# Attention with sums of sizes on ScalarE, no bias matmuls, and a new order of steps

**Trace summary.** One profiled execution on the slowest core, in us unless ns is written; L12 is line 12 of the kernel. 1 busy time (PEld: TensorE's weight loads), 2 busy tenths in 40 slices (PEclk: granted clock), 3 DMA queues, 4 the chain that ended last, 5 costly groups with the idle time before them and its releaser, 6 DMA issues.

```text
span 1607.1 us, 24370 instructions
## 1 busy us (share of the span) xinstructions
PE 1395.7 (87%) x9268; PEld 788.3 (49%) x9268; DVE 1231.8 (77%) x1934; ACT 911.3 (57%) x1956; POOL 320.9 (20%) x326
## 2 busy tenths in 40 slices
PE   4579999999999999976999999999999203999999
PEld 3356666666666666642444444444444101444444
DVE  7657788888898988746888777688899799745641
ACT  2657787777777778755222222799844696321210
POOL 1124444444444444530111111000000000000000
PEclk9879999999999999978999999999999656999999
DMA  5101111111122221101233332577754995544532
GB/s 203 66 20 63 49 63 63 59 61 62 65 78 80 66 80 54 41 34 53 98 123 116 116 119 98 186 248 248 247 178 170 360 339 185 203 136 160 193 132 79
DMA packets 81812, 200.56 MB, mean 125 GB/s; under 512 B 7712, under 2 KB 7712, under 8 KB 78752
## 3 DMA queue, kind: packets, MB, share of 16 engines
q1 hardware_dynamic: 81696, 199.00, 35.4%
HBM read 128.72 MB, written 70.25 MB: 124 GB/s over the span
## 4 chain that ended last, share of the span: by engine, by line
PE 47%; issue 5%; DVE 1%; DMA 1%; ACT 0%; SPq 0%; POOLq 0%; POOL 0%
PE ffn_banks L1117 30%; PE ffn_banks L1135 16%; DMA ffn_ring<-sigs_dram 1%; PE ffn_banks L1093 1%; DVE ffn_wide L1283 0%; DVE ffn_rises L1288 0%; DVE ffn_peaks L1290 0%; DVE ffn_wide L1282 0%; ACT ffn_rest L1175 0%; ACT ffn_ring L1166 0%; DVE ffn_wide L1421 0%; DVE qg L1383 0%; ACT qg L1175 0%; SPq L1002 0%; PE ffn_banks L1123 0%
## 5 line engine op out<-in xcount | busy, mean ns | idle before, releaser
L1117 PE MATMUL ffn_banks<-ffn_wide,ffn_rest 128*128 128x512 f16 x2304 | 506.2, 381 | 10.4 <-DVE ffn_wide L1283 6.1
L1117 PEld LDWEIGHTS ffn_banks<-ffn_wide,ffn_rest 128*128 128x128 f16 x2304 | 226.1, 98 | 281.1 <-issue 17.3
L1135 PE MATMUL ffn_banks<-ffn_rest,ffn_wide 128*128 128x512 f16 x1152 | 251.2, 382 | 97.0 <-DVE ffn_wide L1428 97.0
L609 ACT ACTIVATE qg<-score_banks,neg_max 128x128 f32<-128x128 f32 (+1 forms) x512 | 207.6, 445 | 53.1 <-DVE neg_max L516 53.1
L1135 PEld LDWEIGHTS ffn_banks<-ffn_rest,ffn_wide 128*128 128x128 f16 x1152 | 113.2, 98 | 235.0 <-issue 100.7
L1175 ACT ACTIVATE ffn_rest<-ffn_banks,ffn_row_back 128x1024 f32<-128x1024 f32 x72 | 79.7, 1107 | 157.1 <-PE ffn_banks L1117 147.4
L1254 ACT ACTIVATE ffn_u_steps<-ffn_ring,ffn_scales 128x1024 int16<-128x1024 f32 x48 | 55.0, 1148 | 158.5 <-DMA ffn_ring<-ups_dram 131.2
L413 POOL TENSOR_TENSOR qg<-qg,per_sum 128x512 f32<-128x512 f32 x64 | 70.1, 1095 | 308.5 <-DVE per_sum L520 308.5
L415 POOL TENSOR_TENSOR qg<-qg,per_sum 128x1024 f32<-128x1024 f32 x64 | 121.1, 1892 | 0.0
L609 ACT ACTIVATION_READ_ACCUMULATOR qg<-score_banks,neg_max 128x1 f32 x512 | 118.9, 232 | 0.0
L657 PE MATMUL ring_banks<-xt,attn_hi 128*128 128x256 f16 x512 | 89.6, 277 | 10.3 <-DVE ct L501 6.3
(11 more groups left out here) (184 smaller groups left out, 2701.6 us busy)
## 6 DMA issues: line engine op xcount, KB each, us to landing
ups_dram<-ffn_rest SPq DMA_DIRECT2D x48, 512.0 KB, 3.1
ffn_ring<-ups_dram SPq DMA_DIRECT2D x48, 512.0 KB, 4.1
ffn_wide<-ups_dram SPq DMA_DIRECT2D x17, 1024.0 KB, 8.0
gates_dram<-ffn_rest SPq DMA_DIRECT2D x24, 512.0 KB, 2.7
ffn_ring<-gates_dram SPq DMA_DIRECT2D x24, 512.0 KB, 4.5
ffn_rest<-w_parts_dram SPq DMA_DIRECT2D x36, 256.0 KB, 4.0
x_in<-in_x SPq DMA_DIRECT2D x16, 512.0 KB, 3.7
qg<-in_ctxt SPq DMA_DIRECT2D x16, 512.0 KB, 4.2
```

The lines of the kernel that those rows point to most:

```text
L609: last = act.activation(prob[:, s % 2, h, lo:hi], score_banks[:, h, lo:hi], ACT.Exp, bias=neg_max[:, s % 2, part, h:h + 1], accum_out=row_ ...
L1117: last = pe.matmul(banks[:, pair_of(s), half, :], w[:, m % 2, wp, c, :], xq[:, xp, n, c, :], start=(k == 0), stop=(k == 3 * DC - 1))
L1135: last = pe.matmul(down_banks[:, g % 2, t, :], oq[:, g % 2, op, m, t * P:(t + 1) * P], w_down[:, wp, wk, c], start=(start and k == 0), sto ...
```

**Old kernel.**

- measured, median of 3 (lowest to highest): 1608.95 us (1607.89 to 1610.02)
- profiled execution, its own time / its span: 1608.93 us / 1607.1 us
- TensorE (PE) busy over the span: 1395.7 us, 87%
- VectorE (DVE) / ScalarE (ACT) / GpSimd (POOL) busy: 1231.8 / 911.3 / 320.9 us
- mean granted TensorE clock: 0.946
- 20 to 40 us: PE / DVE / ACT busy of 20 us, clock: 12.70 / 17.47 / 8.25, 0.83
- 40 to 60 us: 11.82 / 16.59 / 14.85, 0.83
- 60 to 80 us: 12.05 / 10.56 / 9.78, 0.83
- 80 to 120 us (of 40 us): 30.83 / 20.72 / 20.30, 0.79
- 200 to 400 us (of 200 us): 186.56 / 176.16 / 158.81, 1.00
- 400 to 600 us (of 200 us): 183.59 / 175.99 / 154.51, 1.00
- 680 to 720 us (of 40 us): 30.07 / 19.28 / 23.08, 0.79
- 760 to 1170 us (of 410 us): 405.73 / 327.40 / 204.60, 1.00
- ScalarE activation of 128x1024 (L1175): 1107 ns
- ScalarE accumulator read (L609): 232 ns

**Task.**

```python
q = (Q @ Wq.T + bq); k = (K @ Wk.T + bk); v = (V @ Wv.T + bv)      # Q = layernorm(x), K = V = ctx
q, k = rope(q), rope(k)
probs = softmax(where(causal, q @ k.T / sqrt(HD), -inf))
x = x + (probs @ v) @ Wo.T + bo
# feed-forward weights: blocks of 32 in 4 bits
s  = maximum(max(abs(wb)) / 7, 1e-12)
wq = clip(round(wb / s), -8, 7) * s
```

**Modification.** The power of two of a tensor is no longer taken from its largest size but from the sum of its sizes: ScalarE sums the absolute values (`accum_out`) and TensorE adds the sums over partitions with matmuls of one column. The spreading products and the `join` steps are gone. The value bias is added when the heads are read from PSUM, so that the bias matmuls and the steps around them are gone. The two rotary products become one operation over a joint table. Rounding of a weight goes through an int16 tile, in one pass less. The context's first set is batch 0 alone. Every engine's list is reordered, and loads of attention weights are halved.

```diff
-JOINS = ((0, 3), (3, 2)) + tuple((4 + n, 1) for n in range(1, 9))
+JOINS = ((0, 3), (3, 2)) + tuple((5 + n, 1) for n in range(9))
+SUM_SCALE = 2.0 ** -17
+HEADROOM = 2.0 ** 4
...
-PE_LINE = ("S0 PT3-1 V1 PV3-1 YT0-2 QK3 S1 PT0 QK0+1 YT1-2 PV0 S2 O0-1 PT1 QK1+1 XT0+2 O1-1 WT PV1 "
-           "S3 PT2 QK2+1 XT1+2 PV2 V0+1")
-ACT_LINE = ("xn2_0-2 xn2_1-2 Vev0 pte3-1 exps0 Vev1 xn0+2 othi3-1 raw3 ytev0-2 pte0 exps1 othi0 cthi0+2 raw0+1 "
-            "cthi1+2 ytev1-2 exps2 pte1 xthi0+2 raw1+1 whi othi1 pte2 exps3 othi2 xthi1+2 xn1+3 raw2+1")
-DVE_LINE = ("otlo2-1 max0 wqb rope2 recip0 ctlo1+1 peak-2 otlo3-1 bn0+3 max1 wqc rope3 recip1 otlo0 max2 x2_0-1 "
-            "rope0+1 bn1+3 xtlo0+2 recip2 x2_1-1 wlo otlo1 max3 ctlo0+2 rope1+1 recip3 wqa+1 xtlo1+2")
-POOL_LINE = "stat2-2 stat+2 norm3-1 norm0 res-1 wdeq norm1 norm2"
+PE_LINE = ("S0 PT3-1 V1 YT0-2 PV3-1 QK3 S1 PT0 QK0+1 PV0 YT1-2 S2 O0-1 PT1 QK1+1 XT0+2 O1-1 WT PV1 S3 PT2 XT1+2 "
+           "QK2+1 V0+1 PV2")
+ACT_LINE = ("xn2_0-2 Vev0 pte3-1 exps0 xn2_1-2 othi3-1 xn0+2 ytev0-2 Vev1 raw3 pte0 exps1 othi0 cthi0+2 cthi1+2 "
+            "raw0+1 ytev1-2 exps2 pte1 xthi0+2 raw1+1 whi othi1 pte2 exps3 xthi1+2 xn1+3 raw2+1 othi2")
+DVE_LINE = ("otlo2-1 max0 rope2 wqb recip0 wqc otlo3-1 ctlo1+1 peak-2 max1 rope3 bn0+3 recip1 bn1+3 otlo0 max2 "
+            "x2_0-1 ctlo0+2 recip2 rope0+1 xtlo0+2 x2_1-1 wlo otlo1 max3 rope1+1 recip3 xtlo1+2 wqa+1")
+POOL_LINE = "stat+2 stat2-2 norm3-1 norm0 wdeq res-1 norm1 norm2"
...
-PE_BEGIN = ("MX0 XT0 XT1 QK0 QK1 S0 QK2 MX1 QK3 XT0+1 XT1+1 S1 V0 V1 MX2 PT0 BIAS S2 PV0 QK0+1 PT1 S3 QK1+1 PV1 "
-            "XT0+2 XT1+2 PT2 QK2+1 PV2 V0+1")
+PE_BEGIN = ("MX0 XT0 XT1 QK0 QK1 S0 MX2 MX1 QK2 V1 S1 XT0+1 XT1+1 QK3 V0 QK0+1 PT0 S2 PV0 PT1 QK1+1 S3 PV1 XT0+2 "
+            "XT1+2 MX3 PT2 QK2+1 V0+1 PV2")
...
+SUM_AT = (("pte", 0), ("pte", 1))
...
 for i, k in LATE_SETS:
-    DVE_AFTER[i, "recip", 0] = [("scanc", k, 0)]
...
+    ACT_AFTER[i, SUM_AT[0][0], SUM_AT[0][1]] = [("sumc", 0, 2 * k)]
+    ACT_AFTER[i, SUM_AT[1][0], SUM_AT[1][1]] = [("sumc", 0, 2 * k + 1)]
 for k in range(DOWN_SCANS):
-    DVE_AFTER[DOWN_SCAN + k, "recip", 1] = [("scand", k, 0)]
...
+    ACT_AFTER[DOWN_SCAN + k, "pte", 1] = ACT_AFTER.get((DOWN_SCAN + k, "pte", 1), []) + [("sumd", k, 0)]
...
-                    link(dve.tensor_tensor(by_sin[:, :, :], raw[:, s % 2], sin[:, :, :], ALU.mult))
-                    dve.tensor_tensor(by_cos[:, :, :], raw[:, s % 2], cos[:, :, :], ALU.mult).then_inc(raw_used, 1)
+                    dve.tensor_tensor(turns[:, :, :, :], raw[:, s % 2].unsqueeze(1).to_broadcast([P, 2, 2, SEQ]),
+                                      tables[:, :, :, :], ALU.mult).then_inc(raw_used, 1)
...
-                    dve.tensor_tensor(ot[:, i % 2, 1, g, :], banks[:, b, 0:SEQ], ot[:, i % 2, 0, g, :],
-                                      ALU.subtract).then_inc(emptied[b], 1)
+                    dve.scalar_tensor_tensor(out=ot[:, i % 2, 1, g, :], in0=banks[:, b, 0:SEQ], scalar=bv_scaled[:, g:g + 1],
+                                             in1=ot[:, i % 2, 0, g, :], op0=ALU.add, op1=ALU.subtract).then_inc(emptied[b], 1)
...
-                    link(dve.tensor_scalar(w_deq[:, :], w_deq[:, :], MAGIC, MAGIC + WMAX, ALU.add, ALU.min))
-                    link(dve.tensor_scalar(step[:, :], step[:, :], row_inv[:, :], None, ALU.mult))
-                    dve.tensor_scalar(w_deq[:, :], w_deq[:, :], MAGIC - WMAX - 1.0, MAGIC, ALU.max,
-                                      ALU.subtract).then_inc(w_rounded, 1)
+                    link(dve.tensor_tensor(step[:, :], step[:, :], row_inv[:, :].to_broadcast([P, D // QBLOCK]), ALU.mult))
+                    dve.tensor_scalar(w_deq[:, :], w_q[:, :], -WMAX - 1.0, WMAX, ALU.max, ALU.min).then_inc(w_rounded, 1)
...
+            def sum_sizes(src, at):
+                if SUM_TURN[at] > 1:
+                    act.wait_ge(summed, SUM_TURN[at] - 1)
+                act.activation(unread[:, :], src, ACT.Abs, scale=SUM_SCALE, accum_out=sums[:, at:at + 1]).then_inc(summed, 1)
...
-                    act.activation(ot[:, i % 2, 0, g, :], banks[:, b, 0:SEQ], ACT.Copy).then_inc(heads_hi, 1)
+                    act.activation(ot[:, i % 2, 0, g, :], banks[:, b, 0:SEQ], ACT.Identity,
+                                   bias=bv_scaled[:, g:g + 1]).then_inc(heads_hi, 1)
...
                     for k in range(n):
-                        last = pe.matmul(banks[:, b, k * P:(k + 1) * P], ones[:, :], spread[:, k, :], start=True, stop=True)
...
-                if name == "BIAS":
-                    b = open_bank("BIAS", 0, 0)
-                    pe.wait_ge(bv_ready, DC)
-                    for c in range(DC):
-                        last = pe.matmul(banks[:, b, :], bv_cols[:, c, :], raw_w[:, MO, c, :], start=(c == 0),
-                                         stop=(c == DC - 1))
...
+                        parts_of = sums_of_column(lo + k)
+                        for j, at in enumerate(parts_of):
+                            pe.wait_ge(summed, SUM_TURN[at])
+                            last = pe.matmul(banks[:, b, k:k + 1], ones[:, :], sums[:, at:at + 1], start=(j == 0),
+                                             stop=(j == len(parts_of) - 1))
...
```

More of the change, by code:

```diff
@@ L30 @@
 EXPONENT = 0x7F800000
-MAGIC = 1.5 * 2.0 ** 23
 SCORE_SCALE = float(HD) ** -0.5
@@ new lines @@
+ACT_BEGIN = ("sumw0 sumc sumw1 xn0 xn1 xthi0 hi0 cthi1 cthi0 xthi1 hi1 hi2 hi3 sumc+1 raw0 sumw2 sumw3 raw1 xn1+1 "
+             "xn0+1 exps0 hi4 raw2 Vev1 xthi0+1 xthi1+1 hi5 cthi1+1 cthi0+1 exps1 raw3 Vev0 raw0+1 pte0 xn0+2 "
+             "sumc+2 othi0 sumc+3 exps2 pte1 xn1+2 raw1+1 othi1 xthi0+2 xthi1+2 exps3 pte2 cthi0+2 xn1+3 raw2+1 "
+             "othi2 cthi1+2")
+DVE_BEGIN = ("bn0 bn1 scale0 xtlo0 lo0 ctlo1 ctlo0 xtlo1 lo1 bn1+1 lo2 lo3 bn0+1 rope0 max0 scale2 scale1 rope1 "
+             "recip0 bn0+2 lo4 max1 xtlo1+1 xtlo0+1 bn1+2 ctlo1+1 ctlo0+1 rope2 recip1 rope3 max2 otlo0 rope0+1 "
+             "lo5 recip2 max3 otlo1 xtlo0+2 xtlo1+2 scale3 bn0+3 bn1+3 recip3 rope1+1 ctlo0+2")
@@ L140 @@
 POOL_BEGIN = "stat stat+1 norm0 stat+2 norm1 norm2"
+SUM_AT = (("pte", 0), ("pte", 1))
 LATE_SETS = [(2 * k - 3, k) for k in range(2, BATCH // 2)]
[L142 to L145, removed]
+PE_AFTER = {(i, "S", 3): [("MX", 2 + k, 0)] for i, k in LATE_SETS}
+PE_AFTER[DOWN_SCAN + DOWN_SCANS, "S", 2] = [("MX", 10, 0)]
@@ L154 @@
+DVE_AFTER = {(i, "max", 3): [("scale", 2 + k, 0)] for i, k in LATE_SETS}
+DVE_AFTER[DOWN_SCAN + DOWN_SCANS, "max", 2] = [("scale", 10, 0)]
+PE_PLAN = whole_plan(PE_BEGIN, PE_LINE, PE_AFTER)
+ACT_PLAN = whole_plan(ACT_BEGIN, ACT_LINE, ACT_AFTER)
 DVE_PLAN = whole_plan(DVE_BEGIN, DVE_LINE, DVE_AFTER)
@@ L156 @@
 PE_COUNT, ACT_COUNT, DVE_COUNT, POOL_COUNT = (counts_of(p) for p in (PE_PLAN, ACT_PLAN, DVE_PLAN, POOL_PLAN))
-FILLS = {"QK": 1, "PT": 3, "PV": 1, "XT": 1, "V": 1, "O": 1, "YT": 1, "WT": 1, "BIAS": 1, "MX": 1}
+FILLS = {"QK": 1, "PT": 3, "PV": 1, "XT": 1, "V": 1, "O": 1, "YT": 1, "WT": 1, "MX": 1}
+SUM_TURN = {}
+for name, g, i in ACT_PLAN:
+    if name in ("sumw", "sumc", "sumd"):
+        for at in ((2 * g, 2 * g + 1) if name == "sumw" else (8 + i,) if name == "sumc" else (8 + BATCH + g,)):
+            SUM_TURN[at] = len(SUM_TURN) + 1
 def banks_of_fills():
@@ L211, in attend @@
         ones = keep["ones"]
-        spread = buf("spread", [P, 3, P], F32)
+        unread = buf("unread", [P, 2 * D], BF16)
+        sums = buf("sums", [P, 8 + BATCH + DOWN_SCANS], F32)
+        w_q = buf("w_q", [P, D], I16)
         ct = buf("ct", [P, 2, 2, DC, SEQ], F16)
-        by_sin = buf("by_sin", [P, 2, SEQ], F32)
-        by_cos = buf("by_cos", [P, 2, SEQ], F32)
+        turns = buf("turns", [P, 2, 2, SEQ], F32)
         sin_turned = buf("sin_turned", [P, 2, SEQ], F32)
@@ L234, in attend @@
         parts = buf("parts", [P, 2, DC, P], F16)
[L235 to L240, removed]
+        bv_scaled = buf("bv_scaled", [P, DC], F32)
+        top = buf("top", [P, 14], F32)
+        power = buf("power", [P, 14], F32)
+        inv = buf("inv", [P, 14], F32)
+        half = buf("half", [P, 14], F32)
         row_step = buf("row_step", [P, 1], F32)
         row_inv = buf("row_inv", [P, 1], F32)
-        back_k = buf("back_k", [P, BATCH // 2], F32)
+        back_k = buf("back_k", [P, BATCH // 2 + 1], F32)
         back_o = buf("back_o", [P, 1], F32)
@@ L247, in attend, with c_set, sums_of_column @@
         ident = keep["ident"]
-        Q_COL, K_COL, V_COL, O_COL, D_COL = 0, 1, 3, 4, 12
+        Q_COL, K_COL, V_COL, O_COL, D_COL = 0, 1, 3, 4, 13
+        def c_set(i):
+            return i if i < 2 else 1 + i // 2
         def c_col(i):
-            return 2 if i < 2 else 4 + i // 2
+            return 2 if i == 0 else 4 + c_set(i)
+        def sums_of_column(col):
+            if col == D_COL:
+                return [8 + BATCH + k for k in range(DOWN_SCANS)]
+            if col in (Q_COL, K_COL, V_COL, O_COL):
+                m = (Q_COL, K_COL, V_COL, O_COL).index(col)
```

(85 more changed lines are left out.)

48 lines of the change are left out of this document (16 added, 32 removed).

**Predicted.** Attention was taken as bound at first by TensorE's waits for VectorE and ScalarE, then by TensorE itself, over 90% busy. Gains of 17 us in the first stretch and 5 us in the steady one took 1608.95 to 1587 us, range 1570 to 1603.

**Effect.** The kernel now needs 2.9% less time.

The changed kernel takes 1561.97 us (median of 4 runs, 1558.91 to 1562.36) against 1608.42 us (median of 4, 1604.19 to 1610.02): ratio 0.9714, 95% interval 0.9693 to 0.9735, a gain of about 46 us. The forecast was 1587 us, a gain of 22 us, with a range of 1570 to 1603 us.

What follows compares the result with a forecast made beforehand.

Steps and rivals of the forecast that it cites:

- The steady term: Attention's steady part: TensorE over 90% busy with short waits; 8 us given back over thirteen batches, only 5 us kept.
- about 3 us a batch off VectorE: Steady part of attention: VectorE loses the scan, the spreading product and one of two rounding passes, about 3 us a batch.
- a quarter of TensorE's waits: Steady attention: of 24.4 us of waits shown in ten batches, a quarter comes back over thirteen batches, 8 us.
- The cost of ScalarE's sums: Attention: about 1.34 us a sum; 3 us taken back at the start for some ten sums, 1.4 sums a steady batch.
- the slow way that the forecast named: Attention: about 22 late sums each delay exponentials 1.34 us, 29 us against 15 us gained, ending at 1623 us; slower 0.09.
- The first stretch: Attention's first 120 us, TensorE about half busy at reduced clock, waiting mostly for VectorE and ScalarE: net 17 us gained.
- the bias steps: First stretch: 5.45 us of bias matmuls, 4.12 us wait for bias copies, 5.65 us behind the bias sum; 15.2 us gained.
- The 5.65 us wait behind the bias sum: First stretch: TensorE's later wait for VectorE's bias sum, counted as gained in full within the 15.2 us.
- The 3 us counted for earlier scores of the second group: First stretch: half of TensorE's 6.29 us wait for the second scores, gained since VectorE reaches earlier steps sooner.
- no gain in the feed-forward stage: Feed-forward stage: TensorE stays 99% busy while VectorE quantises weights, so the rounding pass saved gives nothing.
- the first projection: First stretch, before this step: sums cost ScalarE about what scans cost VectorE, so only 2 us is given.

**Why the prediction was right in direction and wrong in size.**

**The main cause of the measured outcome.** The gain of 46 us is 28.3 us up to where batch 1 begins its scores (80.67 instead of 108.99 us) and 20.0 us in the steady part from batch 2 to batch 13 (429.6 instead of 449.6 us); 1.8 us is lost in between. Of the 28.3 us, 19.1 us come with the work that was taken out and 9.2 us with the new order of the first batch. The steady part gains because TensorE stands idle for 12.8 us in it instead of 31.9 us, at a granted clock of 1.00 in both kernels. For that two things had to come together: VectorE lost work, and its two steps that take the layer-norm statistics of a later batch's input x now stand right behind the second of a batch's four maxima of the scores. With the changed work and the old order in the later batches, that part took 450.8 us and the kernel 1583.7 us; with nothing but these two steps moved in addition, 434.9 us and 1567.4 us. The same move on the old work made the kernel slower, 1615.5 us, and so did the whole new order on the old work, 1619.6 us.

**The steady term: 5 us forecast, 20.0 us measured. This is the step that failed most.** The forecast took about 3 us a batch off VectorE (measured with the old order kept: 36.3 to 33.0 us busy a batch), counted a quarter of TensorE's waits as given back, 8 us, kept 5 us of it because of the added sums, and had no term for the new order of the later batches. The waits given back were sized about right: with the work gone and the old order kept, TensorE's idle time fell by 7.7 us. But its busy time for the same matmuls rose by 8.9 us, at a granted clock of 0.97 instead of 1.00, and in sum the work alone gave nothing (450.8 against 449.6 us). The order, put at nothing without a reason, is worth 21.2 us on the changed work: 11.5 us of idle time, and 9.8 us of busy time because the clock stays up.

What the forecast missed stood in the profile before, among VectorE's waits: 14.2 us in 400 us before x's statistics, until x landed; with the work gone it was 24.9 us. The forecast looked only at who released TensorE last (ScalarE's exponentials), not at what released ScalarE (VectorE's maximum), nor at what stood before that maximum in VectorE's list: statistics for a batch three further on, waiting for a load. That load starts late because x has a single buffer, which ScalarE must have read first; a second buffer was not tried.

**The clock was left out of the steady term.** With the changed work and the old order, the granted clock fell after the wait of about 2 us before the scores of a batch's third group in eight of eleven batches; two like batches with and without such a fall took 41.08 and 39.49 us, 1.6 us apart. With the two statistics steps moved, the clock stayed at 1.00, and this is 10.6 of the 15.9 us that the move gave. The Trainium skill, TensorE: Matmul & The Clock Gate, section What's actually happening, says that a gate passes the full clock or half of it according to how busy the engine has been; that agrees with falls right after waits. The length of the wait does not decide it alone: in the steady part of the kernel before, six waits of 1.9 to 2.3 us at the same place were followed by a fall only once. What decides it, no run here shows.

**The cost of ScalarE's sums was rightly seen, and smaller than the gain.** In the changed kernel the batches with two sums take 39.9 to 40.1 us and those without 37.8 to 38.3 us: about 2 us for two sums, which ScalarE needs 2.6 us for, together with the matmuls and scale steps behind them. How the 2 us divide was not separated; two batches with one sum and no such steps took 38.1 and 38.0 us, no longer than those without. So the slow way that the forecast named, each late sum delaying the exponentials by its full length, is not borne out. The lists also hold 18 late sums, where the forecast counted about 22. A batch without sums is now near TensorE's bound (busy 37.8 of 38.2 us), where the kernel before took about 40.7 us for most of its batches.

**The first stretch: 17 us forecast, 28.3 us measured, and not by the items counted.** Its largest item was 15.2 us for the bias steps: the bias matmuls, a wait ahead of them and one behind. Without the bias matmuls alone the old kernel was 8.8 us ahead at the scores of batch 0's third group, 6.4 us at batch 1, 0.3 us at batch 5, and took 1609.2 us against 1607.0 us (ratio 1.0007, 0.9994 to 1.0020). The 5.65 us wait behind the bias sum could not be counted: a wait of 4.70 us for GpSimd's normalisation stood right behind it. What gave more than forecast is the rest: with all the changed work and the old order in the first batch, batch 1 begins at 89.91 us, 19.1 us earlier than in the kernel before, and the order of the first batch adds 9.2 us, for which the forecast had no term. The time from these scores to batch 1 was 36.5 us in the kernel before and 37.3 us with the changed work in the old order; only the new first list makes it 20.3 us, at a granted clock of 1.00 where the two others had 0.77 and 0.82. The 3 us counted for earlier scores of the second group came with the work (the wait there was 3.92 instead of 6.29 us with the old first list), but the new list has a wait of 8.10 us ahead of them, and they start only 1.1 us earlier than before.

**Why the first stretch's gain lasted here.** In the old kernel the lead from the bias steps was eaten by batch 5; in the changed kernel an early lead stays: with the first batch's old order it began batch 1 9.2 us later and batch 13 still 7.0 us later. Of the 6.1 us that the old kernel lost from batch 1 to batch 5, 2.97 us are the same 103 matmuls at a lower clock, and 2.9 us went in batch 3, half of it at a lower clock and half in a longer wait for the exponentials.

**Right:** no gain in the feed-forward stage from the rounding pass saved there (873.4 to 875.8 us with the pass, 873.3 to 875.6 us without it, four kernels each); and the first projection 3.7 us earlier, where 2 us was forecast.

**Open:** how the 19.1 us of the first stretch divide among scans, spreading products, bias steps, joint rotary product and loads; which of the two moved statistics steps counts; and which of the other moved steps give the 5.3 us by which the whole new order beats these two in the steady stretch.

**What to carry to other kernels.**

When an engine works down a fixed list, unloading it is worth something only if what it then meets first is ready: look in its waits for a transfer or a step that stands ahead of the one on the critical path, and move that one back. Follow a wait to its end, through the engine that released it to what that engine had waited for, before pricing what a change gives; and before counting a wait as gained, ask who would have been the next releaser. Compare TensorE's busy time for the same matmuls as well as its waits: where a wait brings the clock down, it costs more than its own length. Order and load belong together: the same order of the later batches gained 21 us on the lighter load and lost 9 us on the heavier one, so a list tuned for one load is tried again after every change of work.

**What the runs showed of the hardware that was not expected.**

VectorE and GpSimd lengthen each other's operations, and the order of the lists decides which ones meet. From the changed kernel's timeline, GpSimd's rows, then VectorE's:

```profile
314.85 1.90 POOL L425 TENSOR_TENSOR qg<-qg,per_sum 128x1024 f32<-128x1024 f32 x1
...
329.91 2.36 POOL L412 TENSOR_TENSOR x_res<-x_res,bias_row 128x1024 f32<-128x1024 f32 x1 [1.82 <-DMA x_res<-in_x]
```

```profile
315.37 1.40 DVE L531 TENSOR_SCALAR step<-block_max 128x16 f32<-128x16 f32 x1
...
321.65 0.69 DVE L495 TENSOR_TENSOR qg<-turns,sin_turned 128x512 f32<-128x512 f32 x1
330.48 2.34 DVE L495 TENSOR_TENSOR qg<-turns,sin_turned 128x512 f32<-128x512 f32 x1
```

A VectorE operation of 16 columns takes 1.40 us under a GpSimd operation, where the kernel before had 0.54 us, and it ends when GpSimd's does (316.77 and 316.75 us). The same addition takes 0.69 us alone and 2.34 us when GpSimd started first; it ends 0.55 us after GpSimd's operation. The Trainium skill, SBUF — State Buffer, section Who interferes with whom, says that VectorE and GpSimd share one pair of ports under an exclusive lock and that, of two operations that need it, whichever comes second is blocked until the first is done. The addition's row agrees. The small operation ends together with GpSimd's, and which part of it was blocked these rows do not show. With the same changed work this addition took 0.69 us on average from 200 to 600 us in the old order of the later batches and 0.99 us in the new one, GpSimd's product of 1024 columns 1.89 and 2.13 us, and VectorE was busy 33.0 and 34.7 us a batch. What that costs in time was not separated; TensorE waits for GpSimd 2.5 us in these 400 us.

TensorE's clock also answered to short waits, and not always in the same way: the same 103 matmuls ran at a granted clock of 0.79 after a wait of 2.81 us (the kernel before without bias matmuls) and at 1.00 after one of 2.84 us (the kernel before). The first was 6.5 us ahead at that place and lost 2.97 us of it.
